# Down product from split parts brought per block, in an attention and expert kernel

**Profiler page.** How to read it: one execution, slowest core, us unless ns; L and a number is a source line. 1 busy time by engine, 2 the same in 40 slices (tenths; PEclk the granted TensorE clock), 3 DMA queues, 4 the chain that set the end, 5 groups by cost and what they waited for, 6 DMA issues and landing times.

```text
span 1963.7 us, 38431 instructions
## 1 busy us (share of the span) xinstructions
PE 1707.7 (87%) x10530; PEld 1292.7 (66%) x10531; DVE 1231.1 (63%) x2778; ACT 940.7 (48%) x1538; POOL 950.8 (48%) x844
## 2 busy tenths in 40 slices
PE   3789788988898989898888837999999999999997
PEld 2466566666666666666666525777777777777776
DVE  3567788888887889888888674433444334433343
ACT  2366576867686768676776751111111111111111
POOL 4454666766676767675765432222222222222222
PEclk8789899999999999999999868999999999999999
DMA  5536445454545454445353332332333323333232
GB/s 158 114 89 151 112 110 120 118 110 105 123 116 111 110 117 125 102 119 109 92 127 78 128 128 68 49 50 47 50 47 49 48 48 47 50 50 48 46 50 41
DMA packets 138334, 174.73 MB, mean 89 GB/s; under 512 B 15024, under 2 KB 125872, under 8 KB 130224
## 3 DMA queue, kind: packets, MB, share of 16 engines
q1 hardware_dynamic: 111984, 137.93, 29.5%
q0 software_dynamic: 25728, 35.67, 10.8%
q10 hardware_dynamic: 576, 0.56, 0.1%
HBM read 102.98 MB, written 70.59 MB: 88 GB/s over the span
## 4 chain that ended last, share of the span: by engine, by line
PE 46%; DMA 15%; issue 11%; ACT 9%; SPq 8%; DVE 4%; POOL 1%; ACTq 0%; POOLq 0%; DVEq 0%
DMA scores_mem<-q_parts 14%; PE ps_job L1560 12%; PE ps_st L1522 9%; PE ps_st L1540 9%; SPq L494 4%; PE ps_sm L1531 3%; PE ps_sm L1385 3%; PE ps_job L1350 2%; ACT att_mem L739 2%; PE ps_sm L1549 2%; PE ps_job L1322 2%; PE ps_st L1368 2%; ACT stage_mem L768 2%; PE ps_job L1396 2%; DVE stage_mem L939 1%
## 5 line engine op out<-in xcount | busy, mean ns | idle before, releaser
L699 POOL DMA_INDIRECT out_rows<-ysb,xb x136 | 212.1, 1559 | 564.8 <-DVE ysb L1292 536.1
L969 DVE TENSOR_REDUCE mx<-ps_sm 128x2 f32<-128x512 f32 x512 | 332.7, 682 | 123.0 <-PE ps_sm L1385 121.7
L925 ACT COPY gu_T<-ps_sm 128x512 f32<-128x512 f32 x136 | 79.9, 588 | 612.7 <-PE ps_sm L1531 612.7
L1267 DVE CAST xb_T<-ps_sm 128x256 fp32r<-128x256 f32 x136 | 57.8, 425 | 410.0 <-PE ps_sm L1549 410.0
L739 ACT ACTIVATE att_mem<-ps_st 128x1024 f32<-128x1024 f32 x256 | 262.6, 1039 | 90.5 <-PE ps_st L1368 89.7
L1385 PE MATMUL ps_sm<-scores_mem 96*128 96x256 bf16 x1024 | 195.4, 296 | 118.0 <-DMA scores_mem<-q_parts 99.8
L1560 PE MATMUL ps_job<-wd_all,gu_T 128*128 x1088 | 265.7, 387 | 27.8 <-issue 26.7
L1560 PEld LDWEIGHTS ps_job<-wd_all,gu_T 128*128 128x128 f32 x1088 | 195.7, 190 | 66.6 <-issue 44.3
L1385 PEld LDWEIGHTS ps_sm<-scores_mem 96*128 96x128 bf16 x1024 | 91.2, 102 | 199.1 <-issue 71.9
L1522 PE MATMUL ps_st<-wg_high,xb_T 128*128 x544 | 215.6, 437 | 2.3 <-DVE xb_T L939 2.2
L594 POOL TENSOR_TENSOR mid_mem<-stage_mem 128x512 f32<-128x512 f32 x64 | 81.1, 1267 | 255.5 <-ACT stage_mem L726 251.4
(11 more groups left out here) (155 smaller groups left out, 3284.6 us busy)
## 6 DMA issues: line engine op xcount, KB each, us to landing
scores_mem<-k_parts SPq DMA_DIRECT2D x192, 128.0 KB, 5.3
xb<-sorted_rows SPq DMA_DIRECT2D x136, 136.0 KB, 2.1
k_parts<-stage_mem SPq DMA_DIRECT2D x32, 384.0 KB, 2.8
q_parts<-stage_mem SPq DMA_DIRECT2D x32, 384.0 KB, 2.8
scores_mem<-q_parts SPq DMA_DIRECT2D x32, 384.0 KB, 8.3
stage_mem<-in_xT SPq DMA_DIRECT2D x32, 256.0 KB, 4.1
scores_mem<-q_parts SPq DMA_DIRECT2D x32, 256.0 KB, 8.7
mid_mem<-in_xT SPq DMA_DIRECT2D x32, 256.0 KB, 4.8
```

Source lines behind the costliest of these rows:

```text
L699: pool.indirect_dma_start(out=out, out_offset=bass.IndirectOffsetOnAxis(ap=xb[:, n.par, ROW_ID:ROW_ID + 1].bitcast(U32), axis=0), in_=ysb[ ...
L969: v.tensor_reduce(mx[:, :, h], ps_sm[h % 2][:], AX.X, ALU.max).then_inc(v_max.sem, 1)
```

**Starting point.**

| what | value |
| --- | --- |
| median of three runs | 1961.56 us |
| the profiled execution, its own time | 1965.49 us |
| span of its profile | 1963.7 us |
| mean granted clock of TensorE | 0.948 of full |
| busy shares of the span: PE, PEld, DVE, ACT, POOL | 87%, 66%, 63%, 48%, 48% |
| 1200 to 1900 us (block loop): PE busy, granted clock, DMA share, rate | 672.69 of 700 us, 1.00, 0.30, 48 GB/s |
| 1080 to 1100 us (end of the first stage, with 1 MB weight loads): DMA share, rate | 0.67, 258 GB/s |
| 20 to 60 us (first steps): PE busy, granted clock | 19.82 of 40 us, 0.79 then 0.50 |
| 60 to 100 us: PE busy, DVE busy, ACT busy | 30.03, 17.82 and 17.66 of 40 us |
| one ACT pass over 128x1024 f32 (exp, 256 of them) | 1039 ns |

**Computes.**

```python
x = x + attention(cond(x, cond_1024))        # 32 batches of 256 tokens, width 256, 16 heads
h = cond2(x, cond_1024)                      # gates and cumulative sums over the tokens
# the part that the change is about: 8 experts, the best two of each token
combine = zeros(T, 8).at[arange(T)[:, None], topk_idx].add(topk_w)
for e in range(8):
    g = silu(h @ gate_proj_w[e])             # 256 -> 512
    u = h @ up_proj_w[e]                     # 256 -> 512
    y = g * u @ down_proj_w[e]               # 512 -> 256
    out = out + y * combine[:, e:e + 1]
return x + out
```

**Change tried.**

- In steps 0 and 3 of the first stage the down weights of four experts each (2 MB) are loaded in pieces of 256 words, ACT copies them to a high part and DVE subtracts for a low part, and both parts are stored to DRAM (4 MB for four experts). The gate weights are loaded from step 5 on instead of step 4, after these stores.
- In the block loop both parts of the expert's down weights (1 MB) are loaded for every block into one of two buffers, once the down product of two blocks before is done. The load of 4 MB of down weights at the end of the first stage is gone.
- gu is split into a high part (ACT copy to fp32r) and a low part (DVE subtract). The down product is four fp32r matmuls of 512 columns (high against high and low) and four of 256 columns (low against high) instead of four fp32 matmuls of 256 columns. DVE scales and adds two halves of the result in place of scaling one.
- x has eight buffers instead of four. TensorE turns x of the next block right behind the gate product, and reads the expert's column from the table once a turn instead of twice. ACT does silu ahead of the copy of gu.

```diff
-XBUF = 4
+XBUF = 8
+DOWN_STEPS = (0, 3)
+            def take_down(e):
+                sp.dma_start(wd_raw[:, e % (NE // 2), :, 1], w_down[...]).then_inc(wd_raw_in, 16)
+            def keep_down(e):
+                sp.wait_ge(wd_low_made, e + 1)
+                sp.dma_start(wd_parts[:, :, e * 2 * FF:e * 2 * FF + 2 * FF],
+                             wd_raw[:, e % (NE // 2)].rearrange("p (h k) x d -> p h (k x d)", h=2)).then_inc(wd_stored, 16)
...
+            def load_down(n):
+                if n.has(2):
+                    sp.wait_ge(f_y.sem, f_y.of(n.back(2)))
+                column = sp.value_load(exp_tab[0:1, bass.ds(n.index, 1)], min_val=0, max_val=(NE - 1) * 2 * FF)
+                sp.dma_start(wd_in[:, n.par % 2].bitcast(F32).rearrange("p (h k) d -> p h (k d)", h=2),
+                             wd_parts[:, :, bass.ds(column, 2 * FF)]).then_inc(wd_loaded.sems[n.par], 16)
...
+            def down_high(e):            # ACT, at the end of steps 0 and 3
+                act.wait_ge(wd_raw_in, 16 * (NE // 2) * (1 + e // (NE // 2)))
+                act.copy(wd_low[:, e % (NE // 2), :, 0], wd_raw[:, e % (NE // 2), :, 1]).then_inc(wd_high_made, 1)
+            def down_low(e):             # DVE, at the end of steps 0 and 3
+                v.wait_ge(wd_high_made, e + 1)
+                tt(wd_low[:, e % (NE // 2), :, 1], wd_raw[:, e % (NE // 2), :, 1], wd_raw[:, e % (NE // 2), :, 0],
+                   ALU.subtract).then_inc(wd_low_made, 1)
...
+                if n_d.there:            # DVE
+                    v.wait_ge(f_guT.sem, f_guT.of(n_d))
+                    tt(gu_T[:, 1].rearrange("p a t -> p (a t)"), ps_tg,
+                       gu_T[:, 0].rearrange("p a t -> p (a t)").bitcast(F32), ALU.subtract).then_inc(f_guL.sem, 1)
...
                 if n_d.there:
-                    at = pe_.value_load(exp_tab[0:1, bass.ds(n_d.index, 1)], min_val=0, max_val=(NE - 1) * 2 * FF)
+                    pe_.wait_ge(wd_loaded.sems[n_d.par], wd_loaded.of(n_d))
                     pe_.wait_ge(f_guT.sem, f_guT.of(n_d))
                     for k in range(4):
-                        last = pe_.matmul(ps_y[n_d.par % 2][:, 0:D], gu_T[:, k], wd_all[:, bass.ds(at + k * D, D)],
-                                          start=(k == 0), stop=(k == 3))
+                        pe_.matmul(ps_y[n_d.par % 2][:, 0:2 * D], gu_T[:, 0, k], wd_in[:, n_d.par % 2, k],
+                                   start=(k == 0), stop=False)
+                    pe_.wait_ge(f_guL.sem, f_guL.of(n_d))
+                    for k in range(4):
+                        last = pe_.matmul(ps_y[n_d.par % 2][:, 0:D], gu_T[:, 1, k], wd_in[:, n_d.par % 2, k, 0:D],
+                                          start=False, stop=(k == 3))
                     last.then_inc(f_y.sem, 1)
```

More of the change, by code:

```diff
@@ L46 @@
 SMALL_AT = {name: (sum(list(SMALL_SIZES.values())[:n]), size) for n, (name, size) in enumerate(SMALL_SIZES.items())}
-LATE_WORDS = XBUF * ROW + 4 * D + 4 * FF
+LATE_WORDS = 4 * ROW + 4 * D + 4 * FF
 MID_WORDS = NE * 2 * FF + LATE_WORDS
+EARLY_MEM = NE * 2 * FF * 2 + NE * 4 * D + 18 * 2 * NT + MID_WORDS
 PARTS = 4
 PAD_HALF = NE // 2
+DOWN_STEPS = (0, 3)
 STAGE_NAMES = [
@@ L184, in build @@
         sorted_rows = nc.dram_tensor("sorted_rows", (SORTED, ROW), F32).ap()
+        wd_parts = nc.dram_tensor("wd_parts", (P, 2, NE * 2 * FF), F32).ap()
         with ExitStack() as pipeline:
@@ L200, in build @@
         wu_high = sb("wu_high", [P, NE * 2 * FF], F32R)
-        gu_T, ysb = sb("gu_T", [P, 4, P]), sb("ysb", [P, 2, D])
-        wd_all = sb("wd_all", [P, NE * 4 * D])
+        gu_T = sb("gu_T", [P, 2, 4, P], F32R)
+        wd_in = sb("wd_in", [P, 2, 4, 2 * D], F32R)
+        ysb = sb("ysb", [P, 2, D])
         xb_T = sb("xb_T", [P, 2, 2, 2, P], F32R)
@@ L205, in build @@
         silu, gu = sb("silu", [P, 2, FF]), sb("gu", [P, 2, FF])
+        sb("rest", [P, EARLY_MEM - (4 * NE * 2 * FF + 2 * 4 * P + 2 * 4 * 2 * D + 2 * D + 8 * P + XBUF * ROW + 4 * FF)])
         def over(mem):
@@ L245, in build @@
         eps_sb = sb("eps_sb", [P, 1])
+        wd_raw = gate_mem.rearrange("p (s k x d) -> p s k x d", s=NE // 2, k=4, x=2, d=D)
+        wd_low = gate_mem.bitcast(F32R).rearrange("p (s k x d) -> p s k x d", s=NE // 2, k=4, x=2, d=D)
         early = over(stage_mem)
@@ L386, in build @@
         xb_in, added = transfer("xb_in", 1, XBUF), transfer("added", 1, XBUF)
+        wd_loaded = transfer("wd_loaded", 1, XBUF)
+        wd_raw_in, wd_high_made, wd_low_made, wd_stored = (sem(f"wd_{n}") for n in ("raw_in", "high_made", "low_made", "stored"))
         f_tx, f_g, f_u, f_tg, f_y = (event(f"f_{n}") for n in ("tx", "g", "u", "tg", "y"))
+        f_guL, f_y0 = event("f_guL"), event("f_y0")
         f_xh, f_xT, f_silu, f_gu, f_guT, f_out = (event(f"f_{n}") for n in ("xh", "xT", "silu", "gu", "guT", "out"))
@@ L430, in load_experts @@
                 sp.dma_start(part_of(to, n), part_of(frm, n)).then_inc(done, 16)
+            def take_down(e):
+                sp.dma_start(wd_raw[:, e % (NE // 2), :, 1],
+                             w_down[:, e * 4 * D:e * 4 * D + 4 * D].rearrange("p (k d) -> p k d", k=4)).then_inc(wd_raw_in, 16)
+            def keep_down(e):
+                sp.wait_ge(wd_low_made, e + 1)
+                sp.dma_start(wd_parts[:, :, e * 2 * FF:e * 2 * FF + 2 * FF],
+                             wd_raw[:, e % (NE // 2)].rearrange("p (h k) x d -> p h (k x d)", h=2)).then_inc(wd_stored, 16)
             def load_x(a):
@@ L535, in step_and_weights @@
                     sp.dma_start(out[TOKENS:TOKENS + P, :], pad_rows[:, 0:D]).then_inc(tail_zeroed, 16)
-                if s.i is None and 4 <= s.offset < 4 + PARTS:
-                    load_experts(gate_mem, w_gate, s.offset - 4, gate_w_in)
+                if s.i is None and s.offset in DOWN_STEPS:
+                    half = DOWN_STEPS.index(s.offset)
+                    if half:
+                        sp.wait_ge(wd_stored, 16 * NE // 2)
+                    for e in range(NE // 2):
+                        take_down(half * NE // 2 + e)
+                if s.i is None and s.offset - 1 in DOWN_STEPS:
+                    half = DOWN_STEPS.index(s.offset - 1)
+                    for e in range(NE // 2):
+                        keep_down(half * NE // 2 + e)
+                if s.i is None and 0 <= s.offset - DOWN_STEPS[1] - 2 < PARTS:
+                    if s.offset == DOWN_STEPS[1] + 2:
+                        sp.wait_ge(wd_stored, 16 * NE)
+                    load_experts(gate_mem, w_gate, s.offset - DOWN_STEPS[1] - 2, gate_w_in)
                 if s.i is None and s.offset == UP_STEP:
@@ L544, in step_and_weights @@
                         load_experts(stage_mem, w_up, n, up_w_in)
[L545 to L552, removed]
             all_steps(sp, step_and_weights)
@@ L563, in _ @@
             sp.wait_ge(x1_stored.sems[Batch(None, NB - 1).par], x1_stored.of(Batch(None, NB - 1)))
-            load_experts(wd_all, w_down, PARTS - 1, down_w_in)
             sp.wait_ge(pads_in, 16 * NE)
@@ L578, in load_block, with loads @@
                 sp.dma_start(xb[:, n.par], sorted_rows[bass.ds(row, P), :]).then_inc(xb_in.sems[n.par], 16)
-            for k in range(XBUF):
+            def load_down(n):
+                if n.has(2):
+                    sp.wait_ge(f_y.sem, f_y.of(n.back(2)))
+                sp.sem_inc(sp_waits_passed, 1)
+                column = sp.value_load(exp_tab[0:1, bass.ds(n.index, 1)], min_val=0, max_val=(NE - 1) * 2 * FF)
+                sp.dma_start(wd_in[:, n.par % 2].bitcast(F32).rearrange("p (h k) d -> p h (k d)", h=2),
+                             wd_parts[:, :, bass.ds(column, 2 * FF)]).then_inc(wd_loaded.sems[n.par], 16)
+            AHEAD = XBUF // 2
+            for k in range(AHEAD):
                 load_block(Batch(None, k, NBLK, XBUF))
-            with sp.Fori(0, NBLK // XBUF - 1) as i:
+            sp.wait_ge(tables_ready, 3)
+            def loads(i, base):
                 for k in range(XBUF):
-                    load_block(Batch(i, XBUF + k, NBLK, XBUF))
+                    load_down(Batch(i, base + k, NBLK, XBUF))
+                    x = Batch(i, base + k + AHEAD, NBLK, XBUF)
+                    if x.i is not None or x.offset < NBLK:
+                        load_block(x)
+            loads(None, 0)
+            with sp.Fori(0, NBLK // XBUF - 2) as i:
+                loads(i, XBUF)
+            loads(None, NBLK - XBUF)
             for k in range(XBUF):
@@ L910, in step @@
                 admit(n("a_i"))
+                if s.i is None and s.offset in DOWN_STEPS:
+                    for e in range(NE // 2):
+                        down_high(DOWN_STEPS.index(s.offset) * NE // 2 + e)
             act.wait_ge(setup_done, SETUP_DONE)
@@ L920, in ffn @@
             def ffn(n_g, n_t):
[L921 to L925, removed]
                 if n_g.there:
@@ L930, in ffn @@
```

(35 more changed lines are left out.)

**Forecast.** TensorE was taken to bound the block loop, at 5.6 us a block against 5.16 without gaps. The sum was 1961.6 - 41 + 10 + 20 - 2 = 1948.6 us, predicted as 1949 us, range 1915 to 2005.

**After the run.** Change in run time: +2.1%.

The changed kernel took 2004.8 us (median of four runs, 1989.1 to 2009.5) against 1961.9 us: 1.021 times the time before, 95% interval 1.015 to 1.027. It is slower by 43 us. The profiled execution is the longest of the four: it took 2009.51 us with a span of 2007.7 us, 44.0 us longer than that of before.

What follows compares the result with a forecast made beforehand.

Steps and rivals of the forecast that it cites:

- -41 for gaps: Block loop: one table read less and x brought well ahead remove 0.3 of 0.42 us of gaps, 136 times: 41 us less.
- +10 for the adds: Block loop: an add, 3.8 us to landing, waits for the one before and can stretch to a turn's length: 10 us back.
- +20 for the first steps: First stage: 2 MB loaded and four 1.1 us passes on ACT and DVE, twice, plus 8 MB stored: 20 us more.
- -2 for the end of the first stage: End of the first stage, ahead of the block loop: a gain of 2 us.
- The down product itself hardly changes: Block loop, TensorE: eight weight loads before and after, 1.6 us before and 1.5 to 1.7 us after.
- The load makes the DMA engines 85% to over 100% busy: Block loop: the new 1 MB load costs 2.7 or 3.9 us of all DMA engines beside 1.7 us now, per turn.
- The strongest way to the other side: Block loop: load and adds fill the DMA engines, turn 5.8 us, kernel 2010 us; slower overall had chance 0.30.

**Why the prediction was wrong.**

The main cause of the outcome: the change does speed up TensorE's part of the block loop, from 5.6 us a turn to 4.9, but its load of 1 MB per block stretches each indirect add from 3.8 to 4.8 us, and as adds go strictly one after another the turn stays at 5.5 to 5.6 us. With that load cut to 128 KB the loop took 663.6 us instead of 755.2, and the kernel 1901.3 us instead of 2004.8; with the load kept and the adds going into two arrays in turn, so that they overlap in pairs, 676.5 and 1932.3 us. Both kernels leave something out of the result (most of the down weights, and the sum of the two arrays), so their times are what the waits are worth and not what a finished kernel would take. The loop gained 3.4 us over the 758.6 of before, and the splitting of the weights in the first steps cost 41 us (31 to 44 in three kernels with the same first stage) that nothing paid back.

Term by term, the prediction's sum was -41 for gaps, +10 for the adds, +20 for the first steps and -2 for the end of the first stage, 13 us less in all. The profiled executions, with one that loads 128 KB per block to part the first two, give -95, +92, +41 and 0, and +6 at the end of the loop, which the sum didn't have: 44 us more.

Point by point:

- *The down product itself hardly changes, 1.6 to between 1.5 and 1.7 us.* Right. Undisturbed, it takes 1.5 us: 0.88 us for the four weight loads ahead of 512 columns and 0.65 for the other four.
- *The gaps shrink, 41 us less.* The mechanism was right, and a second gain was put at nothing. With a load of 128 KB instead of 1 MB per block the loop fell by 95 us (758.6 to 663.6). The gaps went from 0.42 to 0.05 us a turn, 50 us in 136 turns; which of the edits closed them (x brought well ahead, one table read less) was not tested. The other 45 us are a gapless turn of 4.83 us instead of 5.16. In the timelines, without a gap, the turning of gu fell from 0.57 to 0.44 us, the gate product from 1.37 to 1.28, the down product from 1.6 to 1.5. The row after turning x is now another turning; that this order is what makes it cheaper was not tested.
- *An add waits for the one before and can stretch to a turn's length; 10 us taken back.* This is the step that failed. The mechanism was named and mis-sized: it took back 92 us of 95, not 10 of 41. The prediction gave the landing of an add, 3.8 us, and no sum from which the 10 us follow. The period of the adds is landing plus the 0.7 us until the next issue: 3.8 + 0.7 = 4.5 us fits into any turn here, 4.8 + 0.7 = 5.5 us doesn't fit into one of 5.2, and still less into 4.83.
- *The load makes the DMA engines 85% to over 100% busy.* The share was nearly right, 83%. But the share wasn't the limit: with adds overlapping, the engines reached 93% and the turn 5.0 us. The load acts mainly by the latency that it gives to the adds. The Trainium skill, DMA: Bandwidth & Descriptors, section on queues, rings and completion order, says that each DMA engine alternates between the queues that have work, a packet at a time. That agrees with the adds' row (3.8 us beside 128 KB per block, 4.8 beside 1 MB); no run here shows the packets' order itself.
- *The first steps cost 20 us.* This term was mis-sized too. They cost 34 us by the fifth batch's store of queries and 41 us by the start of the loop. With one expert of eight split, the loop began at 1197.2 us, against 1190.0 before and 1231.4 with the change. The passes and raw loads were about what was said: the prediction had eight passes of 1.1 us, and loads and passes of seven experts cost 10 us. The stores were under-sized, at 20 us for seven, where about 11 of the predicted 20 us were left for all eight: issued ahead of the attention's loads, they fill the DMA engines (0.94 from 40 to 60 us), and TensorE waits up to 23.0 us at a time instead of 9.8, while DVE and ACT stand nearly still too. That the clock added to it is not shown. TensorE's granted clock was 0.50 of full, that is 1.2 GHz, from 60 to 80 us, after a stretch with 1.97 us of matmuls in 20; but before, it was 0.50 too in the stretch with nearly the same work 20 us earlier (9.70 us of matmuls, here 10.60).
- *The end of the first stage gains 2 us.* No gain shows in the profiled executions: from DVE's last pass over the maxima to the first gate product it is 96.5 us before (1093.5 to 1190.0) and 97.7 after (1133.7 to 1231.4). But in the four changed kernels of the experiments it is 94.3 to 96.0 us, so that 2 us are within the spread. The end of the loop lost 6 us that the sum left out: the adds lag behind TensorE, which starts the last matmul of its gate products 21.1 us ahead of the end instead of 15.1. The same figure is 15.5 us with 128 KB per block.

The strongest way to the other side was put at 2010 us, by load and adds filling the DMA engines and a turn of 5.8 us. The time was near, but by another way: the turn got no slower than before (5.55 us against 5.58); it failed to get faster, and the first steps did the rest. DMA engines that are full are not what held it, since with the adds freed to overlap they did more in a shorter turn.

**What to carry to other kernels.**

For every chain in which one transfer waits for the last (ordered adds, a buffer handed round), write down its own period, landing plus the time to the next issue, beside the turn of the bounding engine, both as it is and as it will be once the change has made it shorter. A load that the DMA engines can carry by its share may still stretch such a chain past the turn; if it does, let transfers overlap before making the engine faster. One-time preparation in a pipeline's first steps was paid in full here, 34 us by the fifth batch. Its stores stood in the queue ahead of the loads that the pipeline waits for; putting them behind these is worth a try, but no run here shows what it gives.

**What the runs showed of the hardware.**

- Indirect adds of 128 rows of 1 KB took 3.8 us from issue to landing with the DMA engines busy for 30% or 43%, 4.8 us at 83%, and 7.1 us at 93% with two under way.
- The 1 MB load in rows of 4 KB took 5.8 us beside the adds, with the 16 engines at a share of 0.83 and 237 GB/s, and 7.1 us at 0.93 and 263 GB/s (1350 to 1800 us).
- Turning 128x512 of gu (four 128x128 pieces) took 0.57 us behind the gate product and 0.44 us behind the turning of x, by the starts in the timelines.
- Blocks that all read the same 1 MB of DRAM had a loop 8 to 11 us shorter (747.3 and 744.6 against 755.2 us) than blocks that read their own expert's, with adds that landed in 4.7 instead of 4.8 us; why stays open.
